# Four units in the ring of probabilities, six places in the stacks of queries and keys

## The chip, the cores and the metric

The kernel runs on one core of a Trainium2 chip. The metric is the device time of one execution in microseconds (us). Before the change the median of three runs is 494.74 us (494.25 to 496.01). Everything below about single instructions comes from one profiled execution of the same program, which took 490.32 us, of which 488.6 us lie between its first and its last instruction (the span).

## The reference, cut to what matters

A "macaron" block on an input of 2 x 1024 tokens with 128 features: half a feed-forward step, full attention, half a feed-forward step, each with a layer norm and a residual.

```python
x = x + 0.5 * ffn(layernorm(x))
x = x + attn(layernorm(x))
x = x + 0.5 * ffn(layernorm(x))

def attn(x):                                  # 16 heads of size 8, batch 2, 1024 tokens
    q, k, v = heads(Wq, bq), heads(Wk, bk), heads(Wv, bv)
    scores = einsum('bhqd,bhkd->bhqk', q, k) / sqrt(8)
    scores = where(key later than query, -1e12, scores)
    probs = softmax(scores)
    return einsum('bhqk,bhkd->bhqd', probs, v) @ Wm + bm
```

`ffn` is a mixture of 16 experts (the two best are weighted) with one shared expert. It is computed for all experts at once, and the change does not touch it, but for one thing: its scratch tiles lie in the same memory as the ring of probabilities.

## The kernel before, in words

All five engines run their own program and meet by semaphores. TensorE (PE) multiplies, ScalarE (ACT) takes exponentials and copies out of PSUM, VectorE (DVE) takes maxima, GpSimd (POOL) masks, and SyncE (SP) issues DMAs. The order of the work of each engine is written out by hand; there is no planner. The first feed-forward step takes about the first 160 us of the span, the attention the stretch to about 372 us, the second feed-forward step the rest.

**Sets.** The 16 heads of the 2 batches are worked in eight sets N = 0 to 7 (`NN`) of four heads. A set's queries and keys are laid out as stacks in `Qs` and `Ks`: products of bf16 parts, so that a bf16 matmul with 48 rows gives the fp32 score. SP loads them from a DRAM buffer `rows` by `load_stack` (line 365). Before the change each of the eight sets has a place of its own. Sets 0 to 3 are loaded before the attention begins; sets 4 to 7 are issued in SP's passes N = 1 to 4, each pass behind two small transfers of `load_shift` (lines 371 and 374), which write two rows of maxima into the query stack.

**Units.** Within a set the scores are made transposed (keys on partitions) in twelve units u = 0 to 11 (`UNITS`): a unit is one group of 128 keys against one half (512) of the queries. Units 0 to 3 belong to the first half, units 4 to 11 to the second; the causal mask shortens units 0 to 3 and 8 to 11 (512, 384, 256, 128 queries). A wide unit has four tiles, one for each head, and one of 256 or 128 queries has two tiles of two heads each. Written (u, x), tile x of unit u.

For each tile PE makes the scores (`scores_t`, line 940) in one of three PSUM banks, and ACT takes the exponential (line 717) into `pr`. PE may fill a bank only when the exponential three tiles back is done. When all tiles of a unit are there, and POOL has masked a diagonal one (line 495), PE multiplies them with the values (`pv`, line 954).

**The ring.** `pr` is a ring of `NPB` units. ACT waits ahead of the first tile of each unit (the `ge` in the loop over U):

```python
ge(act, pv_done, U - NPB + 1)
```

With `NPB = 3`, unit 3's exponential waits for `pv` of unit 0, unit 4's for `pv` of unit 1, and so on.

**PE's order.** The table `VALUES_AT` (line 93) says behind which score tile PE multiplies which unit: `pv(0)` comes behind tile (3, 1), `pv(1)` behind (4, 1), `pv(2)` behind (5, 0), `pv(3)` behind (5, 3), `pv(4)` behind (6, 2), `pv(5)` behind (7, 1), `pv(6)` behind (8, 0). The last two units of a set, 10 and 11, are multiplied in the block of the next set, behind (0, 2) and (1, 0).

**Turns.** The softmax needs each query's maximum. While set N is exponentiated, PE makes the scores of set N + 1 a first time, in 22 turns (`TURNS`, `a_turn`, lines 907 and 917; placed by `TURNS_AT`, line 90), and DVE takes their maxima (lines 1232 and 1236). Two of them, turn 2 ("max1") and turn 8 ("max0"), turn the maxima around on PE (line 897); DVE writes them out (lines 1224 and 1225) and SP moves them into the query stack. Turns share two pairs of PSUM banks, so PE may begin turn k when DVE has done turn k - 2. Turn 5 comes behind (3, 0), 6 behind (3, 1), 7 behind (4, 1), 8 and 9 behind (4, 3), 10 behind (5, 1), 11 behind (5, 3), 12 behind (6, 2), 13 behind (6, 3). Within one place the turns stand ahead of the `pv`.

The block of set 7 has no turns. In their stead PE turns the outputs back (line 963), projects them (line 975, `project_out`), and starts the second feed-forward step; ACT's copy `evac_atT` (line 661) stands there in ACT's order behind the ring's wait of unit 4.

Of the kernel before, what the change touches and what calls it, by code (L numbers as in the profile page):

```python
# [26 lines left out]
BF16 = mybir.dt.bfloat16  # L27
# [5 lines left out]
P = 128  # L33
D = 128
B, S = 2, 1024
T = B * S
NT = T // P
CH = 512
TC = CH // P
# [7 lines left out]
NQ = 4  # L47
HQ = H // NQ
TB = S // P
CB = S // CH  # L50
PRODUCTS = [(0, 0), (0, 1), (1, 0), (1, 1), (0, 2), (2, 0)]
GROUP = P // 2
PAIRS = HQ // 2
ROWS = len(PRODUCTS) * HS
SHIFT = ROWS
# [27 lines left out]
def turn_no(N, k):  # L83

    if N == NN:
        return NN * NTURN - 1
    return N * NTURN + k - (1 if N or k > OLD else 0)
# [5 lines left out]
VALUES_AT = {(0, 2): 10, (1, 0): 11, (3, 1): 0, (4, 1): 1, (5, 0): 2, (5, 3): 3, (6, 2): 4, (7, 1): 5, (8, 0): 6,  # L93
             (9, 0): 7, (10, 0): 8, (11, 1): 9}
EARLY = TURNS.index("max0")
NPB = 3


G_BANK, U_BANKS, C_BANK, EXTRA_BANK, Y_BANK, FRONT_BANK, SIDE_BANK = 0, (1, 2), 3, 4, 6, 5, 7
# [69 lines left out]
def macaron(nc, x_in, w_gate, w_up, w_down, w_route, Wq, bq, Wk, bk, Wv, bv, Wm, bm, out):  # L169
    ctx = ExitStack()  # L170
    with ctx:
        def sb(name, shape, dt=F32):
            return ctx.enter_context(nc.sbuf_tensor(name, shape, dt))
# [5 lines left out]
        x = sb("x", [P, NT, D])  # L179
# [48 lines left out]
        cp = sb("cp", [P, TC, 3, NR], BF16)  # L228
        cT = sb("cT", [P, 2, CH], BF16)

        Qs = sb("Qs", [P, B, NQ, CB, PAIRS, CH], BF16)
        Ks = sb("Ks", [P, B, NQ, CB, PAIRS, CH], BF16)
        pads = sb("pads", [B * CB * NQ * 2, 2, CH], BF16)
        Vs = sb("Vs", [P, B, TB, H, VC])
        mmx = sb("mmx", [P, 2, 2, HQ, TC])
# [4 lines left out]
        at, atT = xn[:, 1, :, :], xTa  # L240
        pr = sb("pr", [P, NPB, HQ, CH])
        hh = sb("hh", [P, 2, CH], F32R)
# [80 lines left out]
        @blk.sync  # L323
        def _(sp):
            x_v = x_in.rearrange("(n p) d -> p n d", p=P)
            sp.dma_start(x[:, 0:TC, :], x_v[:, 0:TC, :]).then_inc(x_first_loaded, 16)
            sp.dma_start(wr_in, w_route).then_inc(wr_loaded, 16)
            sp.dma_start(wg_in, w_gate.rearrange("d (f p) -> d f p", p=P)).then_inc(wg_loaded, 16)
            sp.dma_start(wu_in, w_up.rearrange("d (f p) -> d f p", p=P)).then_inc(wu_loaded, 16)
            sp.dma_start(wd_in, w_down.rearrange("(f p) d -> p f d", p=P)).then_inc(wd_loaded, 16)  # L330
            sp.dma_start(x[:, TC:, :], x_v[:, TC:, :]).then_inc(x_rest_loaded, 16)
            for w, src in ((wq, Wq), (wk, Wk), (wv, Wv), (wm, Wm)):
                sp.dma_start(w[:], src).then_inc(attn_w_loaded, 16)
            sp.dma_start(bqk[:, 0:1], bq.rearrange("(p a) -> p a", a=1)).then_inc(attn_w_loaded, 16)
            sp.dma_start(bqk[:, 1:2], bk.rearrange("(p a) -> p a", a=1)).then_inc(attn_w_loaded, 16)
            sp.dma_start(bvc[:], bv.rearrange("(p a) -> p a", a=1)).then_inc(attn_w_loaded, 16)
            sp.dma_start(bmb[:], bm.rearrange("(a p) -> a p", a=1).broadcast_to([P, P])).then_inc(attn_w_loaded, 16)


            sp.wait_ge(pads_done, 1)  # L340
            for w in range(2):
                sp.dma_start(rows[w, :, :, :, :, ROWS:, :, :].rearrange("b c n g r p t -> (b c n g) (r p) t"),
                             pads[:, w, :].unsqueeze(1).broadcast_to([B * CB * NQ * 2, PAIRS * (GROUP - ROWS), CH]))\
                    .then_inc(pads_loaded, 16)
            sp.wait_ge(sel_done, 1)
            sp.wait_ge(mask_done, 1)
            for src, dst in ((identb, eye2), (mask, mask2)):
                for g in range(2):
                    sp.dma_start(dst[g * GROUP:(g + 1) * GROUP, 0, :], src[0:GROUP, :]).then_inc(pieces_loaded, 16)
                    sp.dma_start(dst[g * GROUP:(g + 1) * GROUP, 1, :], src[GROUP:P, :]).then_inc(pieces_loaded, 16)  # L350

            def store_parts(k):

                sp.wait_ge(part2_ready, k + 1)
                for w in range(2):
                    for x, product in enumerate(PRODUCTS):
                        sp.dma_start(rows[w, k // CB, k % CB, :, :, x * HS:(x + 1) * HS, :, :]
                                     .rearrange("n g d p t -> (n g) (d p) t"),
                                     qp[k % 2][:, w, product[w], :]).then_inc(parts_stored[k], 16)

            def load_stack(b, n, chunks):

                for c in chunks:
                    for w, stack in enumerate((Qs, Ks)):
                        sp.dma_start(stack[:, b, n, c, :, :].rearrange("r p t -> r (p t)"),
                                     rows[w, b, c, n, :, :, :, :].rearrange("g r p t -> (g r) (p t)"))\
                            .then_inc(stack_loaded[c][n], 16)

            def load_shift(N, half):

                sp.wait_ge(a_done, (turn_no(N, TURNS.index("max0")) if half == 0 else turn_no(N + 1, OLD)) + 1)
                for part in range(2):

                    sp.dma_start(Qs[SHIFT + part:P:GROUP, N // NQ, N % NQ, half, :, :].rearrange("g p t -> g (p t)"),
                                 srow[:, half, part, :]).then_inc(shift_loaded[half], 16)

            store_parts(0)
            sp.wait_ge(pads_loaded, 2 * 16)
            sp.wait_ge(parts_stored[0], STORES * 16)
            load_stack(0, 0, (0,))  # L380
            store_parts(1)
            sp.wait_ge(parts_stored[1], STORES * 16)
            load_stack(0, 0, (1,))
            for n in range(1, NQ):
                load_stack(0, n, range(CB))
            load_shift(0, 0)
            store_parts(CB)
            load_shift(0, 1)
            store_parts(CB + 1)
            for N in range(NN):  # L390
                if N:
                    load_shift(N, 1)
                if N + 1 < NN:
                    load_shift(N + 1, 0)
                if N == 0:
                    for k in range(CB, NCH):
                        sp.wait_ge(parts_stored[k], STORES * 16)
                elif N <= NQ:
                    load_stack(1, N - 1, range(CB))
            for c in range(NCH):  # L400
                sp.wait_ge(ffn_sems[1]["y_added"], c + 1)
                sp.dma_start(out_v[:, c * TC:(c + 1) * TC, :], xs(c)).then_inc(out_stored, 16)
            sp.wait_ge(out_stored, NCH * 16)

        @blk.gpsimd
        def _(pool):
# [83 lines left out]
            for U in range(NN * NU):  # L490
                cc, j = UNITS[U % NU]
                if unit_shape(cc, j)[2]:
                    pool.wait_ge(exp_done, tile_no(U + 1, 0))
                    v = pr[:, U % NPB, :, 0:P]
                    pool.affine_select(out=v, in_=v, compare_op=ALU.is_ge, fill=0.0, base=0,  # L495
# [13 lines left out]
        def _(act):  # L509
# [188 lines left out]
            for U in range(NN * NU):  # L698
                N, u = U // NU, U % NU
                w = unit_shape(*UNITS[u])[1]  # L700

                ge(act, pv_done, U - NPB + 1)
                if N == NN - 1:
# [29 lines left out]
        def _(pe):  # L733
# [142 lines left out]
            def a_turn(N, k):  # L876
# [13 lines left out]
                if turn == "max0" or turn == "max1":  # L890
                    if turn == "max0":
                        half, M = 0, N
                        pe.wait_ge(a_done, turn_no(N, TURNS.index(HALF0[-1])) + 1)
                    else:
                        half, M = 1, N - 1
# [4 lines left out]
                half, pair, i, piece = turn  # L900
                diag = half == piece
                w = (i + 1) * P if diag else CH
                heads = range(PAIRS) if pair == BOTH else (pair,)
                for x, p in enumerate(heads):
                    for g in range(2):
                        r = g * GROUP
                        ins = pe.matmul(ps[:, banks[g], x * w:(x + 1) * w],  # L907
                                        Qs[r:r + ROWS, b, n, half, p, i * P:(i + 1) * P],
                                        Ks[r:r + ROWS, b, n, piece, p, 0:w], start=x == 0, stop=not diag)
                if diag:  # L910
                    for x in range(2):
                        for g in range(2):
                            r = g * GROUP
# [4 lines left out]
                                            start=False, stop=x == 1)  # L918
# [7 lines left out]
            def scores_t(U, x, heads):  # L926
                N, (cc, j) = U // NU, UNITS[U % NU]
                (b, n), i = divmod(N, NQ), tile_no(U, x)

                ge(pe, exp_done, i + 1 - st_ring(i))  # L930
                if x == 0 and j == 0:

                    pe.wait_ge(shift_loaded[cc], (N + 1) * 2 * 16)
                w = unit_shape(cc, j)[1]
                if i == NLAST:
                    pe.wait_ge(a_done, turn_no(NN, OLD) + 1)
                for place, h in enumerate(heads):
                    g, p = divmod(h, PAIRS)
                    r = slice(g * GROUP, g * GROUP + SHIFT + 2)
                    ins = pe.matmul(ps[:, st_bank(i), place * w:(place + 1) * w],  # L940
                                    Ks[r, b, n, j // TC, p, (j % TC) * P:(j % TC + 1) * P],
                                    Qs[r, b, n, cc, p, CH - w:CH], start=True, stop=True)
                ins.then_inc(st_psum, 1)

            def pv(U):
# [82 lines left out]
            for U in range(NN * NU):  # L1028
                N, u = U // NU, U % NU
# [321 lines left out]
```

## Time and profile before

| | us |
|---|---|
| median of 3 runs | 494.74 (494.25 to 496.01) |
| profiled execution | 490.32 |
| its span | 488.6 |
| busy PE / DVE / ACT / POOL | 442.0 / 368.6 / 315.4 / 185.4 |
| granted TensorE clock, mean | 0.981 |
| exponentials (line 717), 320 of them | 153.9 busy, 41.7 idle ahead of them |

The profile is a page with numbered parts (busy time, 40 slices, DMA queues, the chain that ended last, groups of instructions, DMA issues). "Idle ahead of it" is an engine's idle time just before an instruction, and "<-" names what ended it. A PE matmul's row runs from its start to a modelled end, and the next can start before that end, since matmuls are pipelined. PEld is PE's loading of weights, which runs beside the matmuls.

### The profile page before, as it was taken

The page shows a single profiled execution, that of the slowest core. Times are in us where ns is not written, and L with a number is a line of the kernel's source. Part 1 is how long each engine was busy: PE and PEld are TensorE (multiplying, and loading weights), DVE is VectorE, ACT ScalarE, POOL GpSimd, SP SyncE. Part 2 cuts the span into 40 slices and gives each one's busy share as a digit, 9 for nine tenths or more (in the row PEclk, how much of TensorE's full clock was granted, in tenths as well). Part 3 has the DMA queues.
Part 4 walks back from the last instruction along what each step waited for, and adds up shares of the span by engine and source line. Part 5 has one row for each costly group of instructions (what it writes and reads, how often), then busy time and mean ns, then how long its engine had stood idle before and what let it go on. Part 6 is the DMA issues. An engine that isn't in the chain of part 4 may idle for free.

```text
span 488.6 us, 8494 instructions
## 1 busy us (share of the span) xinstructions
PE 442.0 (90%) x3045; PEld 238.8 (49%) x3064; DVE 368.6 (75%) x767; ACT 315.4 (65%) x625; POOL 185.4 (38%) x195
## 2 busy tenths in 40 slices
PE   1599999999995699999999898989898999999995
PEld 0367666676552323233333333332344777767773
DVE  2968767778868779898989898989536696776753
ACT  4454667575453778787878787878696546565542
POOL 6664645544552502121212122222312445454554
PEclk9999999999997899999999999999999999999998
DMA  8800000321653030202020110000000000000000
GB/s 255 185 7 13 1 2 0 109 65 37 208 186 122 25 116 2 89 1 83 7 65 25 53 36 3 1 3 1 2 1 1 1 1 2 1 23 21 1 21 22
DMA packets 21546, 21.99 MB, mean 45 GB/s; under 512 B 2944, under 2 KB 17152, under 8 KB 21504
## 3 DMA queue, kind: packets, MB, share of 16 engines
q1 hardware_dynamic: 21504, 21.45, 14.4%
q8 instruction: 24, 0.39, 0.3%
q14 instruction: 18, 0.15, 0.1%
HBM read 11.74 MB, written 9.44 MB: 43 GB/s over the span
## 4 chain that ended last, share of the span: by engine, by line
PE 71%; ACT 11%; DVE 8%; issue 5%; POOL 4%; DMA 1%; POOLq 0%; DVEq 0%; ACTq 0%
PE ps L954 15%; PE ps L940 10%; PE ps L740 7%; PE ps L742 6%; PE ps L741 6%; PE ps L907 6%; ACT pr L717 6%; PE ps L797 3%; PE ps L800 3%; PE ps L798 3%; PE ps L917 2%; PE ps L784 2%; POOL hl L456 2%; PE ps L846 2%; POOL rstd L417 2%
## 5 line engine op out<-in xcount | busy, mean ns | idle before, releaser
L717 ACT ACTIVATE pr<-ps 128x512 f32<-128x512 f32 (+2 forms) x320 | 153.9, 565 | 41.7 <-PE ps L954 23.7
L456 POOL TENSOR_TENSOR hl<-pr,hh 128x512 fp32r<-128x512 f32 x80 | 103.4, 1294 | 105.0 <-ACT hh L557 105.0
L1236 DVE TENSOR_REDUCE m<-ps 128x2 f32<-128x1024 f32 (+1 forms) x96 | 108.2, 1173 | 4.6 <-PE ps L907 4.2
L495 POOL TENSOR_SCALAR_AFFINE_SELECT pr<-pr 128x512 f32<-128x512 f32 x64 | 42.0, 661 | 157.6 <-ACT pr L717 157.6
L940 PE MATMUL ps<-Qs,Ks 50*128 50x512 bf16 (+3 forms) x384 | 90.3, 333 | 10.7 <-ACT pr L717 9.6
L1148 DVE TENSOR_TENSOR pr<-ps,pr 128x512 f32<-128x512 f32 x80 | 55.1, 689 | 56.3 <-ACT pr L527 47.4
L527 ACT ACTIVATE pr<-ps 128x512 f32<-128x512 f32 x80 | 47.7, 596 | 60.8 <-PE ps L742 60.0
L954 PE MATMUL ps<-pr,Vs 128*9 128x512 f32 (+3 forms) x768 | 80.8, 493 | 0.6 <-POOL pr L495 0.6
L907 PE MATMUL ps<-Ks,Qs 48*128 48x512 bf16 (+3 forms) x384 | 75.9, 337 | 5.7 <-DVE m L1236 4.3
L940 PEld LDWEIGHTS ps<-Qs,Ks 50*128 50x128 bf16 x384 | 26.6, 94 | 92.0 <-ACT pr L717 73.2
L1157 DVE TENSOR_TENSOR pr<-ps,pr 128x512 f32<-128x512 f32 x80 | 54.4, 681 | 1.7 <-POOL hl L456 0.9
L557 ACT ACTIVATE hh<-pr 128x512 fp32r<-128x512 f32 x80 | 49.9, 624 | 7.4 <-DVE pr L1157 7.4
L797 PE MATMUL ps<-hh,wdh 128*128 128x512 f32 x80 | 46.2, 577 | 0.0
L740 PE MATMUL ps<-xTh,wgh 128*128 128x512 f32 x80 | 38.4, 480 | 3.2 <-ACT pr L527 1.6
L917 PE MATMUL ps<-mask,eye 64*128 64x128 bf16 (+2 forms) x384 | 36.8, 221 | 0.0
L800 PE MATMUL ps<-hl,wdh 128*128 128x512 f32 x80 | 32.2, 402 | 2.0 <-POOL hl L456 2.0
L1236 DVE TENSOR_REDUCE mmx<-ps 128x2 f32<-128x768 f32 (+1 forms) x32 | 33.0, 1085 | 0.3 <-PE ps L917 0.3
L740 PE MATMUL ps<-xTh,wuh 128*128 128x512 f32 x80 | 32.6, 408 | 0.0
L742 PE MATMUL ps<-xTh,wgl 128*128 128x512 f32 x80 | 32.1, 402 | 0.0
L741 PE MATMUL ps<-xTl,wgh 128*128 128x512 f32 x80 | 32.1, 401 | 0.0
L742 PE MATMUL ps<-xTh,wul 128*128 128x512 f32 x80 | 31.9, 399 | 0.0
L741 PE MATMUL ps<-xTl,wuh 128*128 128x512 f32 x80 | 31.8, 397 | 0.0
(129 smaller groups left out, 626.9 us busy)
## 6 DMA issues: line engine op xcount, KB each, us to landing
rows<-oT SPq DMA_DIRECT2D x48, 128.0 KB
Qs<-rows SPq DMA_DIRECT2D x16, 256.0 KB, 3.6
Ks<-rows SPq DMA_DIRECT2D x16, 256.0 KB, 4.0
rows<-pads SPq DMA_DIRECT2D x2, 1024.0 KB, 9.5
out_dram<-x SPq DMA_DIRECT2D x4, 256.0 KB, 2.3
x<-in_x SPq DMA_DIRECT2D x1, 768.0 KB, 10.0
oT<-in_w_gate SPq DMA_DIRECT2D x1, 640.0 KB, 4.5
oT<-in_w_up SPq DMA_DIRECT2D x1, 640.0 KB, 6.0
```

The costliest lines, as they stand in the source:

```text
L456: pool.tensor_tensor(hl[:, g % 2, :], hid_h[:, g % 2, :], hh[:, g % 2, :].bitcast(F32), ALU.subtract)\
L717: act.activation(pr[:, U % NPB, h:h + n, 0:w], ps[:, st_bank(i), 0:n * w].rearrange("k (h q) -> k h q", h=n), ACT.Exp)\
L740: pe.matmul(dst, high, xTh[:, c % 2, :], start=True, stop=False)
L741: pe.matmul(dst, high, xTl[:, c % 2, :], start=False, stop=False)
L742: return pe.matmul(dst, low, xTh[:, c % 2, :], start=False, stop=True)
L797: pe.matmul(y, wdh[:, f, :], high, start=f == 0, stop=False)
L907: ins = pe.matmul(ps[:, banks[g], x * w:(x + 1) * w], Qs[r:r + ROWS, b, n, half, p, i * P:(i + 1) * P], Ks[r:r + ROWS, b, n, piece, p, 0:w ...
L940: ins = pe.matmul(ps[:, st_bank(i), place * w:(place + 1) * w], Ks[r, b, n, j // TC, p, (j % TC) * P:(j % TC + 1) * P], Qs[r, b, n, cc, p, ...
L954: ins = pe.matmul(ps[32 * h:32 * h + VC, O_BANK, CH - w:CH], Vs[:, N // NQ, j, (N % NQ) * HQ + h, :], pr[:, U % NPB, h, 0:w], start=j == 0 ...
L1148: dve.tensor_tensor(su[:, g % 3, :], ps[:, U_BANKS[f % 2], :], sg[:, f % 2, :], ALU.mult).then_inc(s["su_done"], 1)
L1157: dve.tensor_tensor(hid_h[:, f % 2, :], ps[:, c_bank(self.use, g), :], su[:, g % 3, :], ALU.mult).then_inc(s["h_ready"], 1)
L1236: dve.reduce_max(old[:, pair:HQ:PAIRS], ps[:, banks[0]:banks[1] + 1, 0:w], AX.X).then_inc(a_done, 1)
```

## The change

The ring holds four units in place of three. So that it fits, `Qs` and `Ks` have six places for the eight sets, and a set's place is its number modulo six: sets 6 and 7 use the places of sets 0 and 1. The first and second half of a set, pairs and columns stay as they are.

```diff
-NPB = 3
+NPB = 4
+NSTACK = 6

-        Qs = sb("Qs", [P, B, NQ, CB, PAIRS, CH], BF16)
-        Ks = sb("Ks", [P, B, NQ, CB, PAIRS, CH], BF16)
+        Qs = sb("Qs", [P, NSTACK, CB, PAIRS, CH], BF16)
+        Ks = sb("Ks", [P, NSTACK, CB, PAIRS, CH], BF16)

-                        sp.dma_start(stack[:, b, n, c, :, :].rearrange("r p t -> r (p t)"),
+                        sp.dma_start(stack[:, (b * NQ + n) % NSTACK, c, :, :].rearrange("r p t -> r (p t)"),

-                    sp.dma_start(Qs[SHIFT + part:P:GROUP, N // NQ, N % NQ, half, :, :].rearrange("g p t -> g (p t)"),
+                    sp.dma_start(Qs[SHIFT + part:P:GROUP, N % NSTACK, half, :, :].rearrange("g p t -> g (p t)"),

-                                        Qs[r:r + ROWS, b, n, half, p, i * P:(i + 1) * P],
-                                        Ks[r:r + ROWS, b, n, piece, p, 0:w], start=x == 0, stop=not diag)
+                                        Qs[r:r + ROWS, N % NSTACK, half, p, i * P:(i + 1) * P],
+                                        Ks[r:r + ROWS, N % NSTACK, piece, p, 0:w], start=x == 0, stop=not diag)

-                                    Ks[r, b, n, j // TC, p, (j % TC) * P:(j % TC + 1) * P],
-                                    Qs[r, b, n, cc, p, CH - w:CH], start=True, stop=True)
+                                    Ks[r, N % NSTACK, j // TC, p, (j % TC) * P:(j % TC + 1) * P],
+                                    Qs[r, N % NSTACK, cc, p, CH - w:CH], start=True, stop=True)
```

No engine has an instruction more or less, no order changes, and no size of a transfer. The wait above stays in the code, with 4 in place of 3 in it.

## Rows read from the trace of the kernel before

**Rows 1.** The page: busy time of the engines, PE's busy tenths and its clock in 40 slices.

```profile
PE 442.0 (90%) x3045; PEld 238.8 (49%) x3064; DVE 368.6 (75%) x767; ACT 315.4 (65%) x625; POOL 185.4 (38%) x195
...
PE   1599999999995699999999898989898999999995
...
PEclk9999999999997899999999999999999999999998
```

**Rows 2.** Windows: stretch, length, busy time by engine (instructions), granted clock, DMA share, GB/s.

```profile
168.00:193.30 25.30, 24.68 (x230) 8.05 (x224) 21.61 (x23) 18.05 (x39) 4.41 (x7) 0.89 0.20 64
193.30:343.60 150.30, 142.84 (x1438) 49.32 (x1437) 132.67 (x148) 119.63 (x254) 30.34 (x49) 1.00 0.09 30
```

**Rows 3.** Waits of ACT, 193.3 to 343.6: waiter, releaser, total us, times, longest.

```profile
ACT pr L717 <- PE ps L954: 16.8, 18, 1.3
```

**Rows 4.** Waits of PE, then of DVE, in the same stretch.

```profile
PE ps L940 <- ACT pr L717: 6.6, 24, 0.4
...
DVE srow L1224 <- PE ps L897: 10.3, 12, 1.4
```

**Rows 5.** Timeline of ACT in the block of set 3: start, length, instruction [idle ahead].

```profile
245.35 1.14 ACT L717 ACTIVATE pr<-ps 128x512 f32<-128x512 f32 x2
247.69 0.66 ACT L717 ACTIVATE pr<-ps 128x256 f32<-128x256 f32 x2 [1.20 <-PE ps L954]
249.62 2.06 ACT L717 ACTIVATE pr<-ps 128x512 f32<-128x512 f32 x4 [1.28 <-PE ps L954]
```

**Rows 6.** Timeline of PE in the same block: tiles (4,0) to (4,3), (5,2), (5,3), turn 11.

```profile
247.55 0.39 PE L940 MATMUL ps<-Qs,Ks 50*128 50x512 bf16 x1
248.13 0.39 PE L940 MATMUL ps<-Qs,Ks 50*128 50x512 bf16 x1 [0.19 <-ACT pr L717]
...
249.49 0.39 PE L940 MATMUL ps<-Qs,Ks 50*128 50x512 bf16 x1
250.28 0.39 PE L940 MATMUL ps<-Qs,Ks 50*128 50x512 bf16 x1 [0.40 <-ACT pr L717]
...
252.12 0.38 PE L940 MATMUL ps<-Qs,Ks 50*128 50x512 bf16 x1
252.68 0.39 PE L940 MATMUL ps<-Qs,Ks 50*128 50x512 bf16 x1 [0.18 <-ACT pr L717]
252.69 0.48 PE L907 MATMUL ps<-Ks,Qs 48*128 48x256 bf16 x3
```

**Rows 7.** Timeline of PE, same block: two neighbouring score tiles that waited for nothing.

```profile
257.95 0.38 PE L940 MATMUL ps<-Qs,Ks 50*128 50x512 bf16 x1
...
258.16 0.38 PE L940 MATMUL ps<-Qs,Ks 50*128 50x512 bf16 x1
```

**Rows 8.** Timeline of DVE in the same block: turns 3 to 6, 7, 8, 9 and 10, and from 13.

```profile
244.23 4.08 DVE L1236 TENSOR_REDUCE mmx<-ps 128x2 f32<-128x768 f32 x4
248.83 0.69 DVE L1232 TENSOR_REDUCE m<-ps 128x4 f32<-128x512 f32 x1 [0.52 <-PE ps L917]
250.91 0.28 DVE L1224 TENSOR_SCALAR srow<-ps 16x128 bf16<-16x128 f32 x1 [1.38 <-PE ps L897]
...
251.43 2.33 DVE L1236 TENSOR_REDUCE m<-ps 128x2 f32<-128x1024 f32 x2
...
256.34 10.00 DVE L1236 TENSOR_REDUCE m<-ps 128x2 f32<-128x1024 f32 x9 [0.32 <-PE ps L907]
```

**Rows 9.** Timeline in the block of set 0: PE's tiles (4,0) and (4,1), ACT's unit 3.

```profile
172.01 1.19 PE L940 MATMUL ps<-Qs,Ks 50*128 50x512 bf16 x2
...
172.14 0.66 ACT L717 ACTIVATE pr<-ps 128x256 f32<-128x256 f32 x2 [2.56 <-PE ps L954]
```

**Rows 10.** Timeline in the block of set 7: ACT's copy and PE's projection behind it.

```profile
351.00 0.69 ACT L661 ACTIVATE xTa<-ps,bvc 128x512 f32<-128x512 f32 x1 [1.01 <-PE ps L954]
...
351.75 1.16 PE L975 MATMUL ps<-wm,xTa 128*128 128x128 f32 x8 [0.49 <-ACT xTa L661]
```

**Rows 11.** Timeline of SP in the block of set 3: the first transfer of set 6.

```profile
252.60 0.41 SPq L365 DMA_DIRECT2D Qs<-rows  x1
```

## The prediction

> **What bounds the kernel now.** The page comes first. PE is the busiest engine, 442.0 of 488.6 us [rows 1], but that is an average over three stages, and the change reaches only the attention. So the windows come next. The blocks of sets 1 to 6 repeat: 150.30 us for six, 25.05 us each [rows 2]. In them PE is busy 142.84 us (95%), DVE 132.67 (88%), ACT 119.63 (80%). PE stands idle for 7.46 us, 1.24 in each block. DVE stands idle for 17.6, 2.9 in each. Neither is idle all over the block: from 256.34 on DVE runs nine maxima without a break, 10.00 us [rows 8], and there DVE sets the pace of the turns. What matters is whether the stall that the change removes lies where DVE, too, is waiting.
>
> Then the waits. ACT waits for the ring (its releaser is a `pv`, line 954) 18 times in six blocks, three times a block, 16.8 us or 2.8 a block [rows 3]. ACT itself has room, so this costs nothing directly. It costs what PE then waits for ACT: 24 times, four a block, 6.6 us, 1.1 a block [rows 4]. DVE's largest wait is for turn 8, 10.3 us in six blocks, up to 1.4 at once [rows 4].
>
> The timeline of one block shows how they hang together. ACT is through with unit 2 at 245.35 + 1.14 = 246.49, and the scores of unit 3 are there, but it waits 1.20 us for `pv(0)`; then 1.28 us for `pv(1)` ahead of unit 4 [rows 5]. The third wait, for `pv(2)`, is what the 2.8 leave: about 0.3. PE reaches (4,1), which needs a bank that the exponential of (3,0) frees, and (4,3), which needs that of (4,0); both are late because of the ring, and so is (5,3) [rows 6].
>
> **The change part by part.**
>
> *The ring.* With four units, unit 3 waits for unit 11 of the set before, unit 4 for `pv(0)`, unit 5 for `pv(1)`. Each of these stands in PE's order ahead of the unit's first score tile, so ACT can't wait for the ring any more: all 2.8 us a block become ordinary waits for scores or vanish. What this gives PE is measured from start to start, since matmuls overlap. Two neighbouring tiles that wait for nothing start 258.16 - 257.95 = 0.21 us apart [rows 7].
>
> - (4,1) starts 248.13 - 247.55 = 0.58 behind (4,0) [rows 6]. Without the ring, unit 3's exponentials run from 246.49 to 247.15 (0.66 for both, rows 5), before (4,0) is even begun. Gain 0.58 - 0.21 = 0.37.
> - (4,3) starts 250.28 - 249.49 = 0.79 behind (4,2) [rows 6]. It needs the exponential of (4,0), whose scores end at 247.55 + 0.39 = 247.94; a quarter of 2.06 later, about 248.5, it is done, and (4,3) is now due at about 249.3. Gain 0.79 - 0.21 = 0.58.
> - (5,3) starts 252.68 - 252.12 = 0.56 behind (5,2), 0.35 over the 0.21. But turn 11 follows it and needs DVE's turn 9. Turns 9 and 10 take 2.33 us from 251.43 [rows 8], so turn 9 ends at about 252.60, and turn 11 starts at 252.69 [rows 6]: it has only 0.09 to give. When ACT is no longer late here, DVE is. DVE's turn 9 stands directly behind turn 8's two writes, which move with PE's (4,3), that is by 0.37 + 0.58 = 0.95. So turn 11 moves by 0.95 to 1.04, not by 1.30. I count nothing for this tile.
>
> Sum for PE: 0.95 us a block.
>
> *Does DVE follow?* Turns 3 to 6 keep it busy from 244.23 to 248.31, turn 7 starts at 248.83 after 0.52 idle, so it can come 0.37 earlier and still find DVE free (248.46). Turn 8 comes after 1.38 idle; turn 7 is then over at 249.15, turn 8 is due at 250.91 - 0.95 = 249.96. Turn 13 waited 0.32 for PE [rows 8]. So DVE has 2.22 us idle between 248 and 257, all of them waits for PE, and the stall removed lies right there. All that DVE does behind it, the unbroken 10.00 us included, starts 0.95 earlier, and PE, which follows DVE there, too. Nothing takes it back before the next block.
>
> At this place a rule bears on how the gain is sized. By the idle ahead of the two tiles, 0.19 and 0.40 [rows 6], the block would gain 0.59 and not 0.95. The Trainium skill ("Perfetto Trace Analysis", Identifying the Most-Contended Engine) says that matmul busy time is a poor measure of how near TensorE is to its limit, because pipelined matmuls fill the row. The rows agree: one tile's row is 0.39 long while the next can start after 0.21. By the rule the start-to-start sum stands, by the busy row it is rival B.
>
> *Block of set 0.* PE ran here at half clock for a while (the mean of 168.0 to 193.3 is 0.89, rows 2). (4,0) and (4,1) take 1.19 together from 172.01, and unit 3's exponentials start at 172.14 [rows 9], so that the first is done at 172.14 + 0.33 = 172.47. At half clock two neighbours start 0.42 apart, 172.43. Gain here 0.04 to 0.1; the step at (4,3) is as in the others, 0.58. Together 0.65.
>
> *Block of set 7.* No turns. `evac_atT` sits behind the ring's wait of unit 4 and starts at 351.00 after 1.01 idle; PE's projection waits 0.49 for it [rows 10]. With the ring wider it starts as soon as its input is there. Gain 0.49, and the rest of the block is a chain behind the projection. Nothing more is counted.
>
> *Six places.* The first transfer of set 6, now into set 0's place, is issued at 252.60, in the block of set 3 [rows 11]; the last reader of set 0 was PE three blocks (75 us) earlier, the first reader of set 6 is a turn in the block of set 5, some 35 us later. SP's order has no new wait. Cost 0; were a transfer late by its own length it would still be hidden by these 35 us. Tiles lie at other addresses; no row shows a price of that, and I bound it by 0 on both sides as no instruction changes its shape. The same goes for the feed-forward scratch, which takes the first two units of the ring, as before.
>
> **The sum.** 6 x 0.95 + 0.65 + 0.49 = 6.8 us. The profiled execution of 490.32 becomes 483.5, its span 481.8. The runs' median is 4.4 us above that execution; I take the same 6.8 off it: 494.74 - 6.8 = 487.9 us, 1.4% faster.
>
> **The rivals.**
>
> *A, more:* turn 11 is not held by DVE, and (5,3) brings its 0.35 as well in seven blocks. For it: its 0.18 idle is put down to ACT. Against: the 0.09 of room at turn 11. Gain 6.8 + 7 x 0.35 = 9.2, time 485.5.
>
> *B, less:* only the visible idle goes, 0.59 a block. Seven blocks and 0.49 make 4.6, time 490.1. For it: PE's row is full otherwise, and the matmuls queued between could have been slowed by something that the wait hid. Against: rows 7.
>
> *C, nothing:* DVE's rate sets the block (its idle being the latency of turns 2 and 8 and not slack), and PE merely waits for DVE where it waited for ACT. Time 494.7. For it: 10.00 us unbroken. Against: DVE's 1.38 ahead of turn 8 has its releaser on PE, and turn 8 itself sat behind (4,3).
>
> *D, slower:* PE's clock. The mean granted was below full in the slices from 147 to 171 us, the same in which PE was busy only 5 and 6 tenths [rows 1], so some of that time was at its lower level (1.2 GHz); PE denser by 4% might be granted less at places. The block of set 0, at 0.89, had 0.11 x 25.30 x 2 = 5.6 us of half clock [rows 2]; on a block that PE bounds this costs at most 2.8 us. From the third such spell on it outweighs the gain; one in every other block makes 4 x 2.8 - 6.8 = +4.4, 499.1 us. Against: the clock was 1.00 throughout 150 us at 95% busy. The Trainium skill ("TensorE: Matmul & The Clock Gate", Part 1) has the clock follow how busy the engine was, and by that a denser PE keeps it; here the trace agrees, with 1.00 in the busy blocks.
>
> **How the numbers follow.** The forecast 0.62, A 0.12, B 0.15, C 0.07, D 0.04. About 0.3%, 1.5 us, is what a measurement of this kernel can tell from no change. Faster by more than that are the forecast, A and B, 0.89; within it is C and a little of B; slower is D, 0.03 to 0.04. The forecast's own range is 487 to 489.5 (0.75 to 1.1 a block). The range for 8 in 10 takes in B and nearly all of A: 485.2 to 490.8.
>
> **What would show it.** Right: in the waits of ACT "L717 <- PE L954" is gone, or nearly; in the block's timeline (4,1) and (4,3) start 0.21 to 0.25 behind their neighbours; the six blocks take 144.6 us in place of 150.3; DVE's idle ahead of turn 8 falls from 1.38 to about 0.8 and that ahead of turn 7 from 0.52 to about 0.15; PE gets a new wait of about 0.3 for DVE at turn 11; the tile of unit 3 that waits 0.3 for ACT ahead of `pv(0)` (the fourth of PE's four waits a block) stays. Rival A would show turn 11 directly behind (5,3); B other gaps opening between PE's starts; C blocks of 25.05 with longer waits "PE <- DVE"; D a granted clock under 1.00 behind 193 us. The forecast is wrong if the six blocks take under 143 or over 146 us, or if a stage outside of the attention changes by more than 1 us.

## The result, and the profile after

The changed kernel takes 481.91 us (median of 4 runs, 481.45 to 482.02) against 494.56 before (4 runs, 494.25 to 496.01): a ratio of 0.9737, 95% interval 0.9717 to 0.9757. That is 12.65 us less, where 6.8 were forecast, and it lies outside of the range given. The profiled execution after took 481.45 us, span 479.7. Against the profiled one of before the span is only 8.9 us shorter, so two questions are open: why a block gains more than forecast, and why the medians moved 3.8 us more than the spans of the profiled executions.

First the page of the changed kernel, for rows 1 (lines stand one lower than before: 941 for 940, 955 for 954, 718 for 717):

```profile
PE 438.2 (91%) x3045; PEld 237.5 (50%) x3064; DVE 368.2 (77%) x767; ACT 315.6 (66%) x625; POOL 185.1 (39%) x195
...
PEclk9989999999998979999999999999998999999998
```

PE and DVE do the same work; DVE's busy time is the same to 0.4 us. The clock has dips near the start and near 365 us that the page of before does not show; they are taken up at the end. Now the windows and waits of the changed kernel for the same six blocks, for [rows 2 to 4]:

```profile
193.35:334.35 141.00, 138.13 (x1438) 47.23 (x1437) 132.41 (x148) 119.66 (x254) 30.06 (x49) 1.00 0.10 32
```

```profile
ACT pr L718 <- PE ps L941: 20.1, 42, 1.0
...
PE ps L941 <- ACT pr L718: 2.0, 6, 0.3
...
DVE srow L1225 <- PE ps L898: 5.5, 12, 0.6
```

Six blocks take 141.0 us in place of 150.3, 23.50 each in place of 25.05: 1.55 less, not 0.95. The instruction counts of PE and DVE in the stretch are the same (1438, 148), so it is the same piece of work. ACT's wait for `pv` is gone altogether, and of PE's four waits for ACT one is left, as forecast. PE is now busy 98% of the stretch and DVE 94%.

Where the extra 0.6 comes from is seen in the timeline of PE in the block of set 2, for [rows 6]: `pv(0)`, tiles (4,0) to (4,3), turn 10 and tiles (5,2) and (5,3), turn 11, `pv(3)`.

```profile
220.02 1.05 PE L955 MATMUL ps<-pr,Vs 128*9 128x512 f32 x8
221.00 0.39 PE L941 MATMUL ps<-Qs,Ks 50*128 50x512 bf16 x2
...
221.60 0.83 PE L955 MATMUL ps<-pr,Vs 128*9 128x384 f32 x8
222.37 0.39 PE L941 MATMUL ps<-Qs,Ks 50*128 50x512 bf16 x2
...
223.99 0.60 PE L908 MATMUL ps<-Ks,Qs 48*128 48x512 bf16 x2
224.21 0.59 PE L941 MATMUL ps<-Qs,Ks 50*128 50x512 bf16 x2
224.78 0.39 PE L908 MATMUL ps<-Ks,Qs 48*128 48x256 bf16 x4
...
225.27 0.41 PE L955 MATMUL ps<-pr,Vs 128*9 128x128 f32 x8
```

And `pv(0)` and `pv(3)` of the kernel before, in the block of set 3:

```profile
246.57 1.05 PE L954 MATMUL ps<-pr,Vs 128*9 128x512 f32 x8
...
253.38 0.41 PE L954 MATMUL ps<-pr,Vs 128*9 128x128 f32 x8
```

Rows of two matmuls (x2) are merged. At 221.00 two tiles of 0.39 fill 0.39 together, and so they do at 222.37: (4,0) and (4,1) run side by side, and (4,2) and (4,3) too. At 224.21 two take 0.59, so there they are 0.2 apart. In order, from `pv(0)` of each block (246.57 before, 220.02 now):

- (4,1) came 0.58 behind (4,0), now with it. The step brings 0.57, where 0.37 was forecast.
- (4,3) came 0.79 behind (4,2), now with it. It brings 0.79, where 0.58 was forecast. `pv(2)` and all up to turn 11 come 1.36 earlier.
- `pv(3)` began 0.69 behind turn 11's start before (253.38 and 252.69), now 0.49 (225.27 and 224.78). It brings 0.20, where nothing was forecast.

The sum is 1.56. From `pv(3)` on the two blocks run alike, 1.56 apart to 0.01 us, up to the next `pv(0)`.

DVE in the same block, for [rows 8]:

```profile
221.71 0.69 DVE L1233 TENSOR_REDUCE m<-ps 128x4 f32<-128x512 f32 x1
223.00 0.28 DVE L1225 TENSOR_SCALAR srow<-ps 16x128 bf16<-16x128 f32 x1 [0.59 <-PE ps L898]
...
223.52 2.33 DVE L1237 TENSOR_REDUCE m<-ps 128x2 f32<-128x1024 f32 x2
```

Its wait ahead of turn 7 is gone, that ahead of turn 8 fell from 1.38 to 0.59, and turn 9 ends at about 224.69. Turn 11 starts on PE at 224.78, right behind it and 0.35 behind (5,3): it waits for DVE, not for ACT, as the prediction said.

The block of set 7, for [rows 10]. ACT's copy and PE's projection in the changed kernel:

```profile
340.68 0.69 ACT L662 ACTIVATE xTa<-ps,bvc 128x512 f32<-128x512 f32 x1 [0.91 <-PE ps L970]
...
341.92 1.16 PE L976 MATMUL ps<-wm,xTa 128*128 128x128 f32 x8
```

The copy now waits for its own input (line 970) and not for a `pv`, and the projection has no wait before it. It starts 2.97 behind this set's `pv(0)` (338.95), where it took 3.53 before (351.75 and 348.22): 0.56 sooner.

### The profile page after: what moved, and what is told of

It is laid out like the page before. It is cut to its first block, busy times and chain, and to the rows that moved or that the text cites. A ratio compares the mean times of both kernels' runs of the same rounds, so it can differ in the third digit from the quotient of the medians.

```text
span 479.7 us, 8493 instructions
## 1 busy us (share of the span) xinstructions
PE 438.2 (91%) x3045; PEld 237.5 (50%) x3064; DVE 368.2 (77%) x767; ACT 315.6 (66%) x625; POOL 185.1 (39%) x195
## 4 chain that ended last, share of the span: by engine, by line
PE 73%; ACT 8%; DVE 8%; issue 5%; POOL 4%; DMA 1%; POOLq 0%; DVEq 0%; ACTq 0%
PE ps L955 15%; PE ps L941 10%; PE ps L741 7%; PE ps L908 7%; PE ps L743 6%; PE ps L742 6%; ACT pr L718 3%; PE ps L798 3%; PE ps L801 3%; PE ps L799 3%; PE ps L785 2%; PE ps L918 2%; POOL hl L457 2%; PE ps L847 2%; POOL rstd L418 2%
## 5 line engine op out<-in xcount | busy, mean ns | idle before, releaser
L941 PE MATMUL ps<-Qs,Ks 50*128 50x512 bf16 (+3 forms) x384 | 83.2, 332 | 5.4 <-ACT pr L718 4.3
L908 PE MATMUL ps<-Ks,Qs 48*128 48x512 bf16 (+3 forms) x384 | 73.2, 337 | 5.8 <-DVE m L1237 4.4
L941 PEld LDWEIGHTS ps<-Qs,Ks 50*128 50x128 bf16 x384 | 25.2, 94 | 81.9 <-ACT pr L718 71.8
L918 PE MATMUL ps<-mask,eye 64*128 64x128 bf16 (+2 forms) x384 | 33.1, 221 | 0.0
L908 PEld LDWEIGHTS ps<-Ks,Qs 48*128 48x128 bf16 x384 | 19.5, 95 | 26.1 <-DVE m L1237 13.7
```

Of the source, the lines that this page charges most:

```text
L908: ins = pe.matmul(ps[:, banks[g], x * w:(x + 1) * w], Qs[r:r + ROWS, N % NSTACK, half, p, i * P:(i + 1) * P], Ks[r:r + ROWS, N % NSTACK, p ...
```

## The experiments

"Block" is the distance from `pv(0)` of one set to that of the next, in the steady part, read from the timeline.

**Where the gain comes from: the memory's places, or the ring.** `r3_six` is the changed kernel with the old ring:

```diff
-NPB = 4
+NPB = 3
```

> The kernel before with only the six places: the ring stays at three units. Theory P (all of the gain comes from the wider ring: 1.55 us a block, because tiles that start late lose their partner in the other half of the array): same as before, 494.6 us within 0.3%, blocks of 25.05 us, ACT waiting for pv 2.8 us a block. Rival Q (part of the gain beyond the forecast comes from where the tiles lie in memory): 3 to 6 us faster than before.

Measured: 494.42 us against 494.36 before, ratio 1.000 (0.9957 to 1.0042, which leaves 2 us either way); blocks of 25.06 us (`pv(0)` at 250.82 and at 275.88). In the steady blocks the places and their addresses cost and bring nothing, and the gain is the ring's. (The ring alone, with eight places, was not tried.) Its waits of ACT over six blocks:

```profile
ACT pr L718 <- PE ps L955: 16.9, 18, 1.3
```

**The changed kernel again,** without an edit, as a measure for the others.

> The changed kernel again, beside the others on the same chip. Both theories: 481.9 us, blocks of 23.50 us. Its runs show how the granted clock spreads, and those of the kernel before beside it whether the 12.65 us of the medians against 8.9 us of the two profiled executions is a matter of the clock: if so, most executions of before have a mean granted clock well under the 0.981 of its profiled one and some 4 us more, while those of the changed kernel stay at 0.967 to 0.971.

Measured: 481.79 us (478.86 to 482.19), blocks of 23.50. Three of the four runs have a granted clock of 0.967 to 0.971, as expected; the one of 478.86 us has 0.983, a miss. The clock of the kernel before is taken up below.

**Why 1.55 and not 0.95: tiles side by side.** A tile uses 50 of PE's 128 rows. Heads 0 and 1 of a set lie in the rows from 0, heads 2 and 3 in those from 64. The order of tiles is 0, 2, 1, 3, so (4,0) and (4,1) lie in different halves. `u3` and `u4` change that order, `u3` with a ring of three:

```diff
-    return [(0,), (2,), (1,), (3,)]
+    return [(0,), (1,), (2,), (3,)]
```

> Ring of three, six places, but the tiles of a wide unit come in the order of heads 0, 1, 2, 3 in place of 0, 2, 1, 3, so that the first two tiles use the same half of PE's rows, and so do the last two. Theory P: neighbours now start 0.21 apart even without a wait; PE has more to do, blocks of 25.2 to 26 us, whole kernel 495 to 502.

> The same order of heads 0, 1, 2, 3 with a ring of four. Theory P: the ring now brings what the record forecast, 0.37 + 0.58 = 0.95 a block, up to 1.2 with what follows, so 7 to 9 us less than u3. Rival R (the 1.55 a block have nothing to do with partners in the two halves, a late start costs PE the same whatever stands beside it): 1.5 a block again, 11 to 12 us less than u3.

Measured: u3 494.45 us, blocks of 25.06; u4 482.61 us, blocks of 23.93. So with the halves taken away the ring brings 1.13 a block, within the 0.95 to 1.2 of theory P; with them it brings 1.56. Rival R, 1.5 again, falls. Two expectations were missed. I expected the blocks of u3 to be longer than 25.05, but with three units neither (4,1) nor (4,3) starts beside its partner in either order. And the two totals differ by 11.8 us, over the 7 to 9 of theory P and within R's 11 to 12; for 1.13 a block that is too much: the totals hold something besides (next part).

The rows of u3, tiles (4,0) and (4,1), and then those of u4, show the step itself: 0.58 apart with three units, as in the kernel before, and 0.23 with four, as I had forecast.

```profile
250.96 0.39 PE L941 MATMUL ps<-Qs,Ks 50*128 50x512 bf16 x1
251.54 0.39 PE L941 MATMUL ps<-Qs,Ks 50*128 50x512 bf16 x1 [0.19 <-ACT pr L718]
```

```profile
244.77 0.39 PE L941 MATMUL ps<-Qs,Ks 50*128 50x512 bf16 x1
245.00 0.38 PE L941 MATMUL ps<-Qs,Ks 50*128 50x512 bf16 x1
```

**Why the medians moved further than the profiled executions: the clock in the block of set 0.** The executions of the kernel before are not spread evenly. Of 43 timed beside the experiments, 7 took 490.0 to 490.5 us, 5 took 491.7 to 492.3, and 31 took 494.2 to 496.6. The short ones have a mean granted clock of 0.981 or 0.982, the middle ones 0.979, the long ones 0.961 to 0.972. The profiled execution on which the prediction rests (490.32 us, 0.981) was a short one. Where the long ones lose is seen in the profile of r3_six, the old ring, which fell into a long one (494.43 us, 0.971). The same stretch, 165 to 195 us, in the kernel before, in r3_six and in the changed kernel:

```profile
165.00:195.00 30.00, 28.93 (x265) 10.25 (x266) 23.94 (x29) 22.75 (x50) 6.06 (x11) 0.89 0.17 54
```

```profile
165.00:195.00 30.00, 28.92 (x211) 8.91 (x212) 20.33 (x22) 19.61 (x41) 5.17 (x8) 0.72 0.17 54
```

```profile
165.00:195.00 30.00, 28.32 (x264) 9.99 (x264) 24.26 (x29) 23.77 (x51) 7.15 (x10) 0.89 0.17 54
```

r3_six has a granted clock of 0.72 here and gets 211 matmuls done in place of 265. From `pv(0)` of set 0 to that of set 1 it takes 30.18 us, the profiled execution of before 26.28, and every block behind is the same to 0.01: 3.9 us lost in one place. The changed kernel took 25.36 and 25.21 in its two profiles. So two kernels take the ring apart by blocks. The wait of `deep_first` has four units in set 0 alone, that of `deep_rest` everywhere else:

```diff
-                ge(act, pv_done, U - NPB + 1)
+                ge(act, pv_done, U - (NPB if N == 0 else 3) + 1)
```

```diff
-                ge(act, pv_done, U - NPB + 1)
+                ge(act, pv_done, U - (3 if N == 0 else NPB) + 1)
```

> The changed kernel, but ACT keeps four units in flight in the block of set 0 alone and waits as with three from set 1 on. Theory K (the medians moved by 4 us more than the steady blocks explain, because with the ring of three PE regains its full clock late in the block of set 0 in most executions): 489 to 490.3 us at the median, which is the short executions of before less one block's gain, and none over 491.5. Rival S (the longer executions of before come from somewhere else, or from the steady blocks): 492.9 to 493.5, spread as before from 490 to 496.

> The other half: three in the block of set 0, four from set 1 on. Theory K: 494.4 less the steady gain of 6 x 1.56 + 0.54 = 9.9, 484.5 at the median, and spread over 4 to 5 us like before, with a few executions near 480.4. Rival S: 482.8, with a spread under 1.5 us.

Measured: deep_first 490.35 us (12 runs, 489.21 to 491.86) against 494.67, ratio 0.992 (0.989 to 0.995). Four units in one block of eight take 4.3 us off the median. Ten of its 12 runs lie under 490.8; the last lies 0.36 over the bound of 491.5 that I had set. deep_rest 483.47 us, 6 runs spread from 479.83 to 486.21: the wide spread stays when set 0's block keeps its three units, and the longest of them is 4 us over the longest of the changed kernel. Its median is 1.0 under the 484.5 expected, with three of six runs in the upper part. In its profile, one of the long ones, the first block took 30.14 and the others 23.50. Rival S falls. The windows of both in the same stretch:

```profile
165.00:195.00 30.00, 28.59 (x268) 10.19 (x270) 24.29 (x30) 23.80 (x52) 7.12 (x11) 0.89 0.17 54
```

```profile
165.00:195.00 30.00, 28.05 (x193) 8.15 (x195) 19.61 (x22) 19.79 (x39) 5.80 (x7) 0.66 0.17 54
```

What is shown is that with four units in this one block PE's long stay at its lower clock (1.2 GHz) becomes rare; with three units it is frequent, but 7 of the 43 executions did without it. What it is in that block that holds the clock down is not shown: PE's rows are as full in r3_six as in the profiled execution of before, 28.92 and 28.93 us of 30, at 0.72 and 0.89.

**Does a fifth unit bring more?** `r5_five` has five units and five places.

```diff
-NPB = 4
-NSTACK = 6
+NPB = 5
+NSTACK = 5
```

> Ring of five, five places. Both theories of the gain: with four no exponential waits for the ring any more, so a fifth unit brings nothing: steady blocks of 23.50 us, 481 to 482.5 in all. Rival (there is still a wait on pv that the profile puts down to scores): 23.2 or less.

Measured: 482.31 us, blocks of 23.50, and ACT's only waits in six blocks are 20.0 us for scores. As expected: four units are enough.

**What sets the block now.** `t8` and `t8t2` move turns 8 and 2 forward:

```diff
-            (4, 1): (7,), (4, 3): (8, 9),
+            (4, 1): (7, 8), (4, 3): (9,),
```

```diff
-(1, 1): (2,)
+(1, 0): (2,)
```

> The changed kernel with turn 8 behind tile (4,1) in place of (4,3). In the changed kernel DVE idles 0.59 a block ahead of turn 8 and 0.32 ahead of turn 2, and little else. Theory V (DVE's rate and these two waits now set the block): 0.3 to 0.6 a block less, 22.9 to 23.2 us, 2 to 4 us less in all, 478 to 480. Rival W (PE sets it now; turn 8 ahead of pv(1) only makes PE wait for turn 6): 23.5 to 23.7 a block, 481.8 to 483.

> As t8, and turn 2 behind tile (1,0) in place of (1,1). Theory V: a further 0.2 to 0.3 a block, 476.5 to 478.5 in all. Rival W: as t8, or worse by what PE then waits for turn 1.

Measured: t8 481.85 us, blocks of 23.86, 0.36 longer; t8t2 480.90 us, blocks of 23.81. The totals hide that the steady blocks got worse (the block from set 0 to set 1 took 24.93 in t8 and 25.25 in t8t2). DVE's wait ahead of turn 8 did vanish, and came back as 0.62 ahead of turn 9, while PE now waited 0.2 for DVE's turn 6 ahead of turn 8. Theory V is wrong for these; rival W has the direction, but its 23.5 to 23.7 is missed as well.

`cut_max` asks directly for the later turns. It leaves out half of the columns of DVE's maximum in those from 13 on:

```diff
-ps[:, banks[0]:banks[1] + 1, 0:w]
+ps[:, banks[0]:banks[1] + 1, 0:(w // 2 if k >= 13 and N else w)]
```

> The changed kernel, but DVE takes the maximum over half of the columns in the turns from 13 on that have one pair of heads (part of the softmax's maximum is left out). DVE has some 4.8 us a block less to do, PE exactly the same. Theory V (DVE's stream sets the 23.50 us): blocks of 22.8 us or less. Rival W (PE's own stream sets them, DVE only touches it): 23.2 to 23.5.

Measured: 478.73 us (2 runs, 477.73 and 479.72), blocks of 23.34. Its windows over six blocks:

```profile
193.30:333.30 140.00, 137.13 (x1441) 46.76 (x1442) 106.69 (x149) 119.51 (x253) 29.89 (x48) 1.00 0.11 32
```

DVE has 26 us less to do in six blocks (106.69 against 132.41), and a block is 0.16 shorter. PE is still at 98%. So DVE's maxima from turn 13 on add 0.16 to the 23.50, as rival W has it. The run leaves the maxima of turns 0 to 12 as they are, and turn 11 still starts 4.76 behind `pv(0)`, 0.35 behind (5,3), held by turn 9. What this wait costs the block was not measured.

**A version that beats both.** `n1` lets turn 8 go ahead of `pv(1)` and moves `pv(1)` back so that PE does not wait for turn 6; `n2` also moves turns 2 and 3 forward.

```diff
-            (4, 1): (7,), (4, 3): (8, 9),
+            (4, 1): (7,), (4, 2): (8,), (4, 3): (9,),
-VALUES_AT: (4, 1): 1
+VALUES_AT: (4, 2): 1
```

```diff
-(1, 1): (2,), (1, 2): (3,),
+(1, 0): (2,), (1, 1): (3,),
```

> The changed kernel with turn 8 behind (4,2) and pv(1) also there, turn 9 alone behind (4,3): turn 8 reaches DVE before pv(1) is multiplied, and PE does not wait for turn 6. DVE's 0.59 ahead of turn 8 falls to 0, but (4,2) and (4,3) are no longer side by side. Theory V: 0.2 to 0.3 a block less, 479.5 to 480.5. Rival W: 0.1 to 0.3 a block more, 482.5 to 483.5.

> n1 with turn 2 behind (1,0) and turn 3 behind (1,1), so that DVE's 0.32 ahead of turn 2 goes too and turn 3 follows at once. Theory V: 0.5 a block less than the changed kernel, 477.5 to 479. Rival W: as n1.

Measured: n1 481.02 us, blocks of 23.48, between the two expectations and in effect no change. n2 477.30 us (4 runs, 476.87 to 477.91), ratio to the kernel before 0.9667 (0.9604 to 0.9729), 4.6 us under the changed kernel's 481.91 (the two were not timed side by side), but not for the reason expected. Its steady blocks are 23.40, only 0.10 shorter. More comes at the edges: 23.77 in place of 25.36 us from set 0 to set 1, 24.23 in place of 24.92 from set 6 to set 7. In its profile PE had its full clock back at about 172.3 us, 0.8 behind `pv(0)` of set 0; in that of the changed kernel at about 175.2, 4.0 behind it. As an estimate, 3.2 us less at half clock are worth 1.6 us where PE is busy throughout, which is all of the first block's 1.59; no run separates clock and order there. And 1.45 of the 3.7 us between the two profiled spans lie behind the last `pv` (116.95 against 118.40), where the order is the same in both: over 355 to 370 us the granted clock is 1.00 in n2 and 0.89 in the changed kernel.

## Why the prediction was right or wrong

The direction and the place were right, and so was the ring's part of the mechanism. The size was not: one step of the sum, (4,1) and (4,3), was sized from the wrong pair of tiles, and the base of the sum was not the usual execution.

*The ring: right.* ACT's waits for `pv` went from 16.8 us in six blocks to none, and PE kept one of its four waits a block. r5_five shows that nothing of the wait is left at four.

*(4,1) and (4,3), 0.37 + 0.58: the step that failed.* I took 0.21 from [rows 7] as what two neighbouring tiles need. The two there are (7,3) and (8,0), heads 3 and 0. They use different halves too, but turn 15, which has matmuls in both halves, stands between them and (7,2):

```profile
257.68 0.39 PE L940 MATMUL ps<-Qs,Ks 50*128 50x512 bf16 x1
257.69 0.33 PE L907 MATMUL ps<-Ks,Qs 48*128 48x384 bf16 x1
...
257.91 0.33 PE L907 MATMUL ps<-Ks,Qs 48*128 48x384 bf16 x1
```

Beside (7,2) at 257.68 the turn's first matmul starts in the other half; its matmul for the half of (7,2) starts 0.23 later. By the program's order (the rows don't name the half) that half stays one tile behind, and this is the 0.21 between (7,3) and (8,0). It is what one tile takes of its own half, not what two tiles in different halves need. The trace of the kernel before had a pair of the right kind, with nothing between: (6,0) and (6,1), two rows of 0.39 within 0.39.

```profile
253.72 0.39 PE L940 MATMUL ps<-Qs,Ks 50*128 50x512 bf16 x2
```

With 0 in place of 0.21 the forecast would have been 0.58 + 0.79 = 1.37 for the two; they measured 0.57 + 0.79 = 1.36. u4 shows the same step with the halves taken away: 0.23 apart, and the gain shrinks to 1.13 a block. The Trainium skill ("TensorEngine Tiling (Array Packing)", Tiling Modes) says that tiles in different rows of the array work independently and can multiply in parallel; the trace agrees, two rows of 0.39 within 0.39.

*Turn 11: right, with a remainder.* It became bound by DVE's turn 9, and (5,3) brought nothing itself. PE's own rows show no wait there; it is seen in the start, 0.35 behind (5,3). But once turn 11 no longer starts beside a late (5,3), `pv(3)` follows it 0.20 sooner. That remainder was missed.

*DVE follows: right.* Its waits ahead of turns 7, 8 and 13 took up the shift. The three steps together are 1.56 where 0.95 stood, and six blocks took 141.0 us: under the 143 that the prediction itself names as a sign of being wrong. The two profiles give 0.92 from set 0 to set 1 (forecast 0.65), six times 1.56 up to set 7, and 0.54 in set 7's block (forecast 0.49): 10.8 against 6.8.

*The base: missed.* The sum was made against one execution, and the 4.4 us between it and the median was carried over as if it were the same before and after. It was not: most executions of before lose about 4 us at the lower clock in the block of set 0, and the wider ring makes that rare (deep_first: 4.3 us off the median, of which about 0.9 is the block's own gain). The warning was in the numbers at hand: all three timed runs stood 3.9 us or more above the profiled one.

The profiled execution of after in turn lost 1.9 us outside of the attention: its first `pv(0)` comes at 171.16 in place of 170.18, and from the last `pv` to the end it takes 118.40 in place of 117.47. Most of this lies in two stretches. In both executions PE's matmuls of 512 columns still take 0.63 us shortly before 26 us, as at 1.2 GHz; they come down to 0.40 at 26.6 us in the one of before and at 28.8 in the one of after. (So the clock of 1.00 that the windows give for before over 0 to 30 us can't be right for all of it.) Over 355 to 370 us the clock is 0.89 after and 1.00 before. So the medians come out of the profiles: 10.8 of the attention, 3.9 of the long stay at the lower clock, less these 1.9, are 12.8; the medians moved by 12.65.

*Six places at 0: right,* by r3_six, ratio 1.000.

*The rivals.* A named a gain at (5,3) itself, which did not come; its 485.5 was nearer only by its number. B, sized by PE's visible idle, gave 0.59 a block and was further off than the forecast. C gave DVE as the bound; DVE's idle took up the whole shift, and cut_max puts the part of DVE's later turns in the new block at 0.16. D had the clock as a risk for a denser PE; the clock stayed at 1.00 in the steady blocks at 98% busy, and in the block of set 0 the opposite came, the long stay at the lower clock became rare. The Trainium skill ("TensorE: Matmul & The Clock Gate", Part 1) has the clock follow how busy the engine was. PE's busy rows don't tell the long stay from the short one here, 28.92 and 28.93 us of 30.

## What to carry to other kernels

When a wait holds back one matmul of a pair that fills different row halves of the array, it costs the whole row of that matmul on top of the wait (0.19 + 0.39 = 0.58 and 0.40 + 0.39 = 0.79 here): measure the spacing on a pair of the same kind, with nothing else queued between, not on any two neighbours. Compare the profiled execution's time and granted clock with those of the other runs before building a sum on it; where they are apart, ask which stretch makes the difference and whether the change touches it. And a deeper ring is worth nothing past the depth at which the producer's waits are gone; here that was four units, and a fifth brought nothing.

## What the runs showed of the hardware

Two matmuls of 50 rows and 512 columns in different halves of PE's rows took 0.39 us together, the same as one; in the same half they started 0.23 apart (u4). Behind the switch from the feed-forward step to the attention, PE came back to full clock at different times with the same work in front of it: at about 173 us in the profiled execution of before and at about 185 in that of r3_six, which differs only in addresses. That is worth 3.9 us, and the executions of the kernel before alone spread over the same 4 us and more. A change of one wait in that block alone made the late return rare.
